# Two engines hand a tile back and forth: clips moved in VectorE's order, finishes moved in GpSimd's, and a clip through even and odd columns

## Chip, cores and metric

One NeuronCore of a Trainium2 chip runs the kernel. The metric is the device time of one execution in microseconds (us). Engines are called by their names or as in the profile: TensorE (PE, its weight loads PEld), VectorE (DVE), ScalarE (ACT), GpSimd (POOL), SyncE (SP, which here issues most DMAs).

## What is computed

Sixteen samples of 512 tokens x 512 channels go through two conditioned linear layers, each added to its input:

```python
U = (mu @ W_dec + b_dec).reshape(B, IN_DIM + 1, K)      # K = 30
param = einsum('bik,kj->bij', U, V)                     # a weight of rank 30 for each sample, and a bias
x = x + einsum('bsd,bde->bse', x, param[:, :-1]) + param[:, -1][:, None]

styles = w @ (affine_w * gain).T + affine_b
dcoefs = rsqrt(sum((weight * styles)**2) + 1e-8)
y = einsum('blc,oc->blo', x * styles, weight) * dcoefs
x = x + clip(y + bias, -256, 256)
```

All is float32 at the interface. `mu` and `w` are both the input `cond_512`, of 16 x 256.

## The kernel before

**Tiles.** A sample is 4 tiles of 128 tokens x 512 channels. A setup of some 70 us computes U for all samples, the styles and `dcoefs` (`d_all`, one row per sample, spread over the partitions). Samples 0 and 1 then overlap the setup and have steps written out by hand. `run_steps` runs samples 2 to 13 in a hardware loop of two samples a turn (`half` 0 and 1), and samples 14 and 15 behind it. Each engine has its own `step(turn, half, ...)`. Within a step the engine's order is that of the code, and semaphores alone tie the engines together.

**The second layer, tile by tile.** For tile t of a sample:

1. TensorE, `main_tile` (L804 to L806): 12 matmuls of 512 columns, three for each of four channel groups c, into one of two PSUM banks `y_ps`. The group c of tile 0 waits for `xm_lo` of that group. From tile 0 on, `main_tile(t)` also waits until the tile before the one ahead of it has been scaled, since that frees its bank.
2. VectorE, `scale_y` (L472): y = `y_ps` * `d_all`.
3. GpSimd, `add_bias` (L656): y = y + `bias_all`.
4. VectorE, `clip` (L478): y clipped in place to +-256.
5. GpSimd, `finish` (L663): x1 = x1 + y, and behind the fourth tile SyncE stores the sample.

**The first layer, for the sample after.** Behind tile 0 TensorE transposes the next sample's x (L752), ScalarE copies it (L303), `product_h` (L769) stands inside tile 1, ScalarE and VectorE form `h_stack` (L313, L316, L438), `add_rank` (L780) adds the rank-30 product to the transposes behind tile 2, and from its result ScalarE makes `xm_hi` (L323) and VectorE `xm_lo` (`split_x1`, L448), four instructions each, the operands of the next sample's main product. `rank_tile` (L788) makes the rank-30 product in token order, and VectorE's `make_x1` (L459) adds it to x. In `main_tile(0)` the rank tile 2 stands behind the third group, and waits until `make_x1` of tile 0 has emptied its bank.

**The order around the change.** VectorE's step of a sample was: `make_x1` 2 and 3, `clip` 3 of the sample before, `scale_y` 0, `clip` 0, `stack_h`, `scale_y` 1, `clip` 1, `scale_y` 2, `split_x1` (4), `make_x1` 0 and 1 of the next sample, `clip` 2, `scale_y` 3. GpSimd's was: `add_bias` 0, `finish` 3 of the sample before, `add_bias` 1, `finish` 0, `add_bias` 2, `finish` 1, `add_bias` 3, `finish` 2. In the last sample VectorE does bias, clip and finish itself (`end_whole_tile`, L579, L581, L583), the last tile in two halves of 256 columns (L625), and GpSimd only has `finish` 3 of sample 14 left. `clip` is also called in the setup, by `clip_first` for sample 0.

```python
def run_steps(eng, step):
    with eng.Fori(*TURNS) as turn:
        for half in range(2):
            step(turn, half, seen=2)
    for half in range(2):
        step(B // 2 - 1, half, seen=2, last=half == 1)
```

Of the kernel before, what the change touches and what calls it, by code (L numbers as in the profile page):

```python
# [22 lines left out]
ALU = mybir.AluOpType  # L23
# [5 lines left out]
def build(nc, x, cond, w_dec, b_dec, v_mat, weight, bias, affine_w, affine_b, out):  # L29
    B, S, C = x.shape  # L30
# [5 lines left out]
    CLAMP = 256.0  # L36
# [11 lines left out]
    NT = TT  # L48
# [3 lines left out]
    HALVES = (slice(0, C // 2), slice(C // 2, C))  # L52
    TILE_STEPS, HALF_STEPS = 3, 4

    ctx = ExitStack()
    with ctx:
        def sb(name, shape, dt=fp32):
            return ctx.enter_context(nc.sbuf_tensor(name, shape, dt))
# [33 lines left out]
        d_all = [sb(f"d_all{n}", [P, C]) for n in range(2)]  # L92
# [12 lines left out]
        y = sb("y", [P, NT, C])  # L105
# [17 lines left out]
        last_ps = (y_ps[1], r_ps)  # L123
# [42 lines left out]
        clipped = sem("clipped")  # L166
        out_ready = sem("out_ready")
        last_y_done = sem("last_y_done")
        last_step = sem("last_step")
# [244 lines left out]
        def _(eng):  # L414
# [37 lines left out]
            def make_x1(turn, half, t, seen):  # L452
                b = 2 * turn + half
                if t == 0 and seen >= 2:

                    eng.wait_ge(out_stored[half], 16 * turn)

                eng.wait_ge(rank_done, NT * b + t + 1)
                eng.tensor_tensor(x1[half][:, t, :], rank_ps[t % 2][:, :], x_in[half][:, t, :], ALU.add)\  # L459
                    .then_inc(x1_made, 1)  # L460

            def scale_y(turn, half, t, seen):
                n = NT * (2 * turn + half) + t
                if t == 0:

                    eng.wait_ge(d_loaded[half], 16 * (turn + 1))
                if seen >= 1:

                    eng.wait_ge(out_ready, n - NT + 1)

                eng.wait_ge(y_done, n + 1)
                eng.tensor_tensor(y[:, t, :], y_ps[t % 2][:, :], d_all[half][:, :], ALU.mult)\  # L472
                    .then_inc(y_scaled, 1)

            def clip(turn, half, t):

                eng.wait_ge(biased, NT * (2 * turn + half) + t + 1)
                eng.tensor_scalar(y[:, t, :], y[:, t, :], CLAMP, -CLAMP, ALU.min, ALU.max).then_inc(clipped, 1)  # L478


            for c in range(CT):
# [30 lines left out]
            for c in range(CT):  # L512
                last = eng.scalar_tensor_tensor(vt_lo[:, c, :], r_ps[:, c * P:(c + 1) * P],
                                                tab_all[:, 0, S0 + c:S0 + c + 1], vt_hi[:, c, :].bitcast(fp32),
                                                ALU.mult, ALU.subtract)
# [61 lines left out]
            def end_tile(half, t, cols, done):  # L577

                eng.tensor_tensor(y[:, t, cols], y[:, t, cols], bias_all[:, cols], ALU.add).then_inc(last_step, 1)  # L579
                eng.wait_ge(last_step, done + 1)  # L580
                eng.tensor_scalar(y[:, t, cols], y[:, t, cols], CLAMP, -CLAMP, ALU.min, ALU.max).then_inc(last_step, 1)  # L581
                eng.wait_ge(last_step, done + 2)
                eng.tensor_tensor(x1[half][:, t, cols], x1[half][:, t, cols], y[:, t, cols], ALU.add)\  # L583
                    .then_inc(last_step, 1)

            def end_whole_tile(half, t):

                eng.wait_ge(y_scaled, NT * (B - 1) + t + 1)
                eng.wait_ge(x1_made, NT * (B - 1) + t + 1)
                end_tile(half, t, slice(0, C), TILE_STEPS * t)  # L590

            def step(turn, half, seen, last=False):
                nxt, prev = (turn + half, 1 - half), (turn + half - 1, 1 - half)
                make_x1(turn, half, 2, seen)
                make_x1(turn, half, 3, seen)
                if seen >= 1:
                    clip(*prev, 3)
                scale_y(turn, half, 0, seen)
                if last:
                    end_whole_tile(half, 0)  # L600
                else:
                    clip(turn, half, 0)
                if not last:
                    stack_h(*nxt)
                scale_y(turn, half, 1, seen)
                if last:
                    end_whole_tile(half, 1)
                else:
                    clip(turn, half, 1)
                scale_y(turn, half, 2, seen)  # L610
                if last:
                    end_whole_tile(half, 2)
                if not last:
                    split_x1(*nxt)
                    make_x1(*nxt, 0, seen + 1)
                    make_x1(*nxt, 1, seen + 1)
                    clip(turn, half, 2)
                    scale_y(turn, half, 3, seen)
                if last:

                    eng.wait_ge(out_ready, NT * (B - 1))
                    for n, cols in enumerate(HALVES):

                        eng.wait_ge(last_y_done, n + 1)
                        eng.tensor_tensor(y[:, NT - 1, cols], last_ps[n][:, cols], d_all[half][:, cols], ALU.mult)\  # L625
                            .then_inc(last_step, 1)

                        eng.wait_ge(last_step, TILE_STEPS * (NT - 1) + HALF_STEPS * n + 1)
                        end_tile(half, NT - 1, cols, TILE_STEPS * (NT - 1) + HALF_STEPS * n + 1)

            run_steps(eng, step)

# [1 line left out]
        @block.gpsimd  # L634
        def _(eng):
            eng.memset(bdec_last[:, :, :], 0.0).then_inc(zeroed, 1)
            eng.memset(v_raw[:, :], 0.0).then_inc(zeroed, 1)
            eng.memset(cond_t[:, :, :], 0.0).then_inc(zeroed, 1)
            eng.memset(ident[:, :], 0.0).then_inc(ident_ready, 1)
            eng.wait_ge(ident_ready, 1)  # L640
            eng.affine_select(out=ident[:, :], in_=ident[:, :], compare_op=ALU.not_equal, fill=1.0,
                              base=0, pattern=[[-1, P]], channel_multiplier=1).then_inc(ident_ready, 1)
            eng.memset(ones[:, :], 1.0).then_inc(zeroed, 1)
            eng.memset(style_sq[:, :, :], 0.0).then_inc(zeroed, 1)
            eng.memset(u_all[:, :, :, :], 0.0).then_inc(zeroed, 1)

            eng.memset(dec_last4[:, :, :, :], 0.0).then_inc(last_ready, 1)
            eng.wait_ge(last_ready, 1)
            eng.wait_ge(last_loaded, 16)
            eng.tensor_copy(dec_last4[:, :, :, 0:K],  # L650
                            dec_last[:, :, :].unsqueeze(2).broadcast_to([P, MT, 4, K])).then_inc(last_ready, 1)

            def add_bias(turn, half, t):

                eng.wait_ge(y_scaled, NT * (2 * turn + half) + t + 1)
                eng.tensor_tensor(y[:, t, :], y[:, t, :], bias_all[:, :], ALU.add).then_inc(biased, 1)  # L656

            def finish(turn, half, t):
                b = 2 * turn + half

                eng.wait_ge(x1_made, NT * b + t + 1)
                eng.wait_ge(clipped, NT * b + t + 1)
                eng.tensor_tensor(x1[half][:, t, :], x1[half][:, t, :], y[:, t, :], ALU.add).then_inc(out_ready, 1)  # L663

            def step(turn, half, seen, last=False):
                if last:
                    finish(turn + half - 1, 1 - half, 3)
                    return
                add_bias(turn, half, 0)
                if seen >= 2:  # L670
                    finish(turn + half - 1, 1 - half, 3)
                for t in range(1, NT):
                    add_bias(turn, half, t)
                    finish(turn, half, t - 1)


            eng.wait_ge(d_loaded[0], 16)
            for t in range(NT):
                eng.wait_ge(first_y_kept, t + 1)
                eng.tensor_tensor(y[:, t, :], y[:, t, :], d_all[0][:, :], ALU.mult).then_inc(y_scaled, 1)  # L680
            eng.wait_ge(bias_loaded, 16)
            for t in range(NT):
                add_bias(0, 0, t)

            def first_x1(t):

                eng.wait_ge(first_rank_kept, t + 1)
                eng.tensor_tensor(x1[0][:, t, :], first_x[:, t, :], first_rank[:, t, :], ALU.add).then_inc(x1_made, 1)  # L688

            for t in range(NT):  # L690
                first_x1(t)
            for t in range(NT):
                finish(0, 0, t)
            step(0, 1, seen=1)
            run_steps(eng, step)


# [291 lines left out]
```

## Time and profile before

| | |
|---|---|
| median of 3 runs | 334.52 us (334.31 to 335.79) |
| the profiled execution: its own time / its span | 337.05 us / 334.9 us |
| PE, matmul busy | 303.6 us (91%) |
| DVE busy | 232.8 us (69%), 356 instructions |
| POOL busy | 166.7 us (50%), 142 instructions |
| ACT busy | 130.8 us (39%) |
| the 60 clips on DVE (L478) | 71.9 us, 1200 ns on average |
| chain that ended last | issue 45%; POOL 25%; DMA 13%; PE 6%; DVE 5% |

The span is the time from the first to the last instruction, and the execution's own time holds also what lies around it. Busy shares are means over the whole span, and say nothing yet of which engine a stage waits for. In the chain, "issue" is time for which the profile names no releaser. The rows further down are lines of a timeline: start in us from the span's start, duration in us, engine, line, operation, output <- inputs, form, count, and in brackets how long the engine sat idle before it and what ended that.

### The profile page before, as it was taken

The numbers are of one execution on the slowest core, as the hardware profiler recorded it, in microseconds if no ns is written. First come the engines' busy times: TensorE is split into PE (matmuls) and PEld (weight loads), VectorE is DVE, ScalarE is ACT, GpSimd is POOL, SyncE is SP. The second block draws the span as 40 slices with busy tenths as digits, with TensorE's granted clock in tenths as the row PEclk, the third lists the DMA queues.
The fourth block names the chain that finished last, engine by engine and source line by source line (L and its number), as shares of the span: only waits on it lengthen the run. The fifth ranks groups of instructions, "written<-read, shape, count | busy, mean of one in ns | idle before, by whom it ended". The sixth has DMA issues, their size and how long they took to land.

```text
span 334.9 us, 5551 instructions
## 1 busy us (share of the span) xinstructions
PE 303.6 (91%) x1931; PEld 227.4 (68%) x1931; DVE 232.8 (69%) x356; ACT 130.8 (39%) x277; POOL 166.7 (50%) x142
## 2 busy tenths in 40 slices
PE   2688997968899999999999999999999999999991
PEld 2654443846677777777777778787878787878661
DVE  0342100679496969797979787878787878787896
ACT  4582311484154243434343434343434343434200
POOL 4000000849645656565656565656565656666640
PEclk9989999879799999999999999999999999999997
DMA  6999999400514343333433343434342524252132
GB/s 189 351 384 391 386 390 367 154 9 1 194 59 145 139 141 143 142 140 133 149 137 145 125 157 125 157 125 157 117 164 110 172 110 172 103 179 94 66 150 101
DMA packets 17919, 55.85 MB, mean 167 GB/s; under 512 B 2088, under 2 KB 10620, under 8 KB 13940
## 3 DMA queue, kind: packets, MB, share of 16 engines
q1 hardware_dynamic: 17440, 55.43, 45.7%
q10 hardware_dynamic: 468, 0.28, 0.5%
q8 instruction: 7, 0.11, 0.1%
q14 instruction: 4, 0.03, 0.0%
HBM read 38.89 MB, written 16.81 MB: 166 GB/s over the span
## 4 chain that ended last, share of the span: by engine, by line
issue 45%; POOL 25%; DMA 13%; PE 6%; DVE 5%; SPq 2%; ACT 2%; POOLq 1%; DVEq 0%; ACTq 0%
POOL x L663 21%; DMA dec<-in_L_cond_W_dec_dram 13%; POOL y L656 3%; SPq L203 2%; DVE y L579 1%; DVE y L472 1%; PE y_ps L880 1%; PE y_ps L804 1%; PE y_ps L716 1%; ACT h_stack L313 1%; POOL x L688 1%; PE y_ps L805 1%; PE y_ps L806 1%; DVE y L581 1%; DVE y L478 1%
## 5 line engine op out<-in xcount | busy, mean ns | idle before, releaser
L656 POOL TENSOR_TENSOR y<-y,bias_all 128x512 f32<-128x512 f32 x60 | 77.2, 1288 | 94.8 <-DVE y L472 94.8
L804 PE MATMUL y_ps<-w_hi,xm_hi 128*128 128x512 f32 x236 | 98.5, 417 | 6.6 <-DVE xm_lo L448 3.3
L478 DVE TENSOR_SCALAR y<-y 128x512 f32<-128x512 f32 x60 | 71.9, 1200 | 39.2 <-POOL y L656 39.2
L806 PE MATMUL y_ps<-w_hi,xm_lo 128*128 128x512 f32 x236 | 93.8, 398 | 0.0
L805 PE MATMUL y_ps<-w_lo,xm_hi 128*128 128x512 f32 x236 | 93.7, 397 | 0.0
L663 POOL TENSOR_TENSOR x<-x,y 128x512 f32<-128x512 f32 x60 | 77.9, 1301 | 0.4 <-DVE y L478 0.4
L303 ACT ACTIVATE xt<-xt_ps 128x512 f32<-128x512 f32 x64 | 33.5, 602 | 80.4 <-PE xt_ps L752 80.4
L804 PEld LDWEIGHTS y_ps<-w_hi,xm_hi 128*128 128x128 f32 x236 | 45.0, 190 | 25.7 <-issue 8.9
L806 PEld LDWEIGHTS y_ps<-w_hi,xm_lo 128*128 128x128 f32 x236 | 44.8, 190 | 10.8
L805 PEld LDWEIGHTS y_ps<-w_lo,xm_hi 128*128 128x128 f32 x236 | 45.1, 191 | 7.9
L323 ACT ACTIVATE xm_hi<-xt_ps,tab 128x512 fp32r<-128x512 f32 x60 | 36.6, 689 | 31.3 <-PE xt_ps L780 31.2
L448 DVE SCALAR_TENSOR_TENSOR xm_lo<-xt_ps,tab,xm_hi 128x512 fp32r<-128x512 f32 x60 | 40.9, 735 | 1.3 <-ACT xm_hi L323 1.3
L472 DVE TENSOR_TENSOR y<-y_ps,d_all 128x512 f32<-128x512 f32 x59 | 40.2, 681 | 0.4
L313 ACT ACTIVATE h_stack<-h_ps,tab 32x128 fp32r<-32x128 f32 x56 | 20.2, 361 | 32.6 <-PE h_ps L769 31.5
L680 POOL TENSOR_TENSOR y<-y,d_all 128x512 f32<-128x512 f32 x4 | 5.0, 1282 | 52.2 <-DMA d_all<-d_dram 52.2
L752 PE MATMUL xt_ps<-ident,x_in 128*128 128x128 f32 x240 | 28.8, 272 | 0.0
L752 PEld LDWEIGHTS xt_ps<-ident,x_in 128*128 128x128 f32 x240 | 27.2, 140 | 1.8
L459 DVE TENSOR_TENSOR x<-r_ps,x_in 128x512 f32<-128x512 f32 x30 | 20.2, 674 | 2.2 <-PE r_ps L788 2.2
L438 DVE SCALAR_TENSOR_TENSOR h_stack<-h_ps,tab,h_stack 32x128 fp32r<-32x128 f32 x56 | 19.5, 348 | 2.4 <-ACT h_stack L313 1.3
L459 DVE TENSOR_TENSOR x<-h_ps,x_in 128x512 f32<-128x512 f32 x30 | 20.2, 675 | 0.9 <-PE h_ps L788 0.9
L716 PE MATMUL y_ps<-dec,cond_t 128*32 128x510 f32 (+1 forms) x128 | 16.2, 585 | 4.7 <-DMA dec<-in_L_cond_W_dec_dram 4.7
L523 DVE TENSOR_TENSOR u_all<-y_ps,bdec_col 128x256 f32<-128x256 f32 (+1 forms) x6 | 3.1, 577 | 23.7 <-PE y_ps L880 23.7
(128 smaller groups left out, 270.6 us busy)
## 6 DMA issues: line engine op xcount, KB each, us to landing
x_in<-in_x_dram SPq DMA_DIRECT2D x15, 1024.0 KB, 6.6
out_dram<-x SPq DMA_DIRECT2D x15, 1024.0 KB, 4.5
dec<-in_L_cond_W_dec_dram SPq DMA_DIRECT2D x14, 1020.0 KB, 14.2
d_all<-d_dram SPq DMA_DIRECT2D x16, 256.0 KB, 3.0
dec<-in_L_cond_W_dec_dram SPq DMA_DIRECT2D x2, 540.0 KB, 11.7
x_in<-in_L_cond_weight_dram SPq DMA_DIRECT2D x1, 1024.0 KB, 8.2
x<-in_x_dram SPq DMA_DIRECT2D x1, 1024.0 KB, 11.6
out_dram<-x SPq DMA_DIRECT2D x3, 256.0 KB, 2.5
```

What stands on the lines that cost most here:

```text
L303: eng.activation(xt[half][:, c, :], xt_ps[:, c, :], ACT.Identity).then_inc(xt_kept, 1)
L323: eng.activation(xm_hi[half][:, c, :], xt_ps[:, c, :], ACT.Identity, scale=tab[half][:, S0 + c:S0 + c + 1]).then_inc(xm_hi_done, 1)
L448: eng.scalar_tensor_tensor(xm_lo[half][:, c, :], xt_ps[:, c, :], tab[half][:, S0 + c:S0 + c + 1], xm_hi[half][:, c, :].bitcast(fp32), ALU. ...
L459: eng.tensor_tensor(x1[half][:, t, :], rank_ps[t % 2][:, :], x_in[half][:, t, :], ALU.add)\
L472: eng.tensor_tensor(y[:, t, :], y_ps[t % 2][:, :], d_all[half][:, :], ALU.mult)\
L478: eng.tensor_scalar(y[:, t, :], y[:, t, :], CLAMP, -CLAMP, ALU.min, ALU.max).then_inc(clipped, 1)
L656: eng.tensor_tensor(y[:, t, :], y[:, t, :], bias_all[:, :], ALU.add).then_inc(biased, 1)
L663: eng.tensor_tensor(x1[half][:, t, :], x1[half][:, t, :], y[:, t, :], ALU.add).then_inc(out_ready, 1)
L752: last = eng.matmul(xt_ps[:, c, t * P:(t + 1) * P], (source or x_in[half])[:, t, c * P:(c + 1) * P], ident[:, :], is_transpose=True, start ...
L804: eng.matmul(bank, xm_hi[half][:, c, toks], w_hi[:, c, :], start=c == 0, stop=False)
L805: eng.matmul(bank, xm_hi[half][:, c, toks], w_lo[:, c, :], start=False, stop=False)
L806: last = eng.matmul(bank, xm_lo[half][:, c, toks], w_hi[:, c, :], start=False, stop=c == CT - 1)
```

## The change

Three edits. VectorE's `clip` goes through a view of the tile as 2 x 256 elements, the even columns and then the odd ones. In VectorE's `step`, `scale_y` 0 is moved ahead of `make_x1` 3 and of `clip` 3 of the sample before, and `scale_y` 3 ahead of `clip` 2; the last sample's branch is written apart. In GpSimd's `step`, `finish` of a tile is issued ahead of `add_bias` of the next tile, no longer behind it. The steps written out for sample 1 on VectorE keep their order; on GpSimd sample 1 goes through `step`, and so gets the new one.

```diff
-                eng.tensor_scalar(y[:, t, :], y[:, t, :], CLAMP, -CLAMP, ALU.min, ALU.max).then_inc(clipped, 1)
+                pairs = y[:, t, :].rearrange("p (n a) -> p a n", a=2)
+                eng.tensor_scalar(pairs, pairs, CLAMP, -CLAMP, ALU.min, ALU.max).then_inc(clipped, 1)
...
                 make_x1(turn, half, 2, seen)
+                scale_y(turn, half, 0, seen)
                 make_x1(turn, half, 3, seen)
-                if seen >= 1:
-                    clip(*prev, 3)
-                scale_y(turn, half, 0, seen)
...
+                clip(*prev, 3)
+                if not last:
                     clip(turn, half, 0)
-                if not last:
                     stack_h(*nxt)
-                scale_y(turn, half, 1, seen)
...
+                    scale_y(turn, half, 1, seen)
                     clip(turn, half, 1)
...
+                    scale_y(turn, half, 2, seen)
                     split_x1(*nxt)
                     make_x1(*nxt, 0, seen + 1)
                     make_x1(*nxt, 1, seen + 1)
+                    scale_y(turn, half, 3, seen)
                     clip(turn, half, 2)
-                    scale_y(turn, half, 3, seen)
...
+                end_whole_tile(half, 0)
+                for t in range(1, NT - 1):
+                    scale_y(turn, half, t, seen)
+                    end_whole_tile(half, t)
...
-                for t in range(1, NT):
-                    add_bias(turn, half, t)
-                    finish(turn, half, t - 1)
+                for t in range(NT - 1):
+                    finish(turn, half, t)
+                    add_bias(turn, half, t + 1)
```

How the instructions stand on VectorE, in the loop, from `make_x1` 0 and 1 of the second sample of a turn (x_1) to its `clip` 0. L459 is `make_x1`, L472 `scale_y`, L478 (L479 in the changed kernel) `clip`; REGISTER_ALU rows compute semaphore values.

```order
-L478 TENSOR_SCALAR y<-y 128x512
 L472 TENSOR_TENSOR y<-y_ps,d_all 128x512
+L479 TENSOR_SCALAR y<-y 128x2x256
 L459 TENSOR_TENSOR x_1<-r_ps,x_in 128x512
-L459 TENSOR_TENSOR x_1<-h_ps,x_in 128x512
-L478 TENSOR_SCALAR y<-y 128x512
 L469 REGISTER_ALU
 L472 TENSOR_TENSOR y<-y_ps,d_all 128x512
-L478 TENSOR_SCALAR y<-y 128x512
+L459 TENSOR_TENSOR x_1<-h_ps,x_in 128x512
+L479 TENSOR_SCALAR y<-y 128x2x256 x2
```

The first `scale_y` (tile 3 of the sample before) now stands ahead of `clip` 2, the second (tile 0) ahead of `make_x1` 3, and `clip` 3 and `clip` 0 follow each other.

GpSimd at the start of a turn, before: L656 is `add_bias`, L663 with x_1 is `finish` 3 of the sample before, with x_0 the sample's own.

```order
L656 TENSOR_TENSOR y<-y,bias_all 128x512
L661 ISA
L663 TENSOR_TENSOR x_1<-x_1,y 128x512
L655 REGISTER_ALU
L656 TENSOR_TENSOR y<-y,bias_all 128x512
L663 TENSOR_TENSOR x_0<-x_0,y 128x512
```

The same place in the changed kernel, where these lines are L652 and L659:

```order
L652 TENSOR_TENSOR y<-y,bias_all 128x512
L657 ISA
L659 TENSOR_TENSOR x_1<-x_1,y 128x512
L659 TENSOR_TENSOR x_0<-x_0,y 128x512
L651 REGISTER_ALU
L652 TENSOR_TENSOR y<-y,bias_all 128x512
```

`finish` 0 has moved ahead of `add_bias` 1, and so on for each tile after it; the number of instructions is the same.

## Rows read from the trace of the kernel before

**Rows 1.** The profile's page, busy time of the engines.

```profile
PE 303.6 (91%) x1931; PEld 227.4 (68%) x1931; DVE 232.8 (69%) x356; ACT 130.8 (39%) x277; POOL 166.7 (50%) x142
```

**Rows 2.** Timeline of VectorE, one sample's period (tile 3 of sample 13 to that of 14).

```profile
300.78 0.68 DVE L472 TENSOR_TENSOR y<-y_ps,d_all 128x512 f32<-128x512 f32 x1
...
302.86 1.50 DVE L478 TENSOR_SCALAR y<-y 128x512 f32<-128x512 f32 x1 [0.21 <-POOL y L656]
...
307.88 1.44 DVE L438 SCALAR_TENSOR_TENSOR h_stack<-h_ps,tab,h_stack 32x128 fp32r<-32x128 f32 x4
309.35 0.69 DVE L472 TENSOR_TENSOR y<-y_ps,d_all 128x512 f32<-128x512 f32 x1
...
312.87 0.68 DVE L472 TENSOR_TENSOR y<-y_ps,d_all 128x512 f32<-128x512 f32 x1
313.47 2.71 DVE L448 SCALAR_TENSOR_TENSOR xm_lo<-xt_ps,tab,xm_hi 128x512 fp32r<-128x512 f32 x4
316.11 0.67 DVE L459 TENSOR_TENSOR x<-r_ps,x_in 128x512 f32<-128x512 f32 x1
...
317.30 0.41 DVE L478 TENSOR_SCALAR y<-y 128x512 f32<-128x512 f32 x1
317.63 0.68 DVE L472 TENSOR_TENSOR y<-y_ps,d_all 128x512 f32<-128x512 f32 x1
```

**Rows 3.** Timeline of GpSimd beside the first rows of it.

```profile
301.53 1.29 POOL L656 TENSOR_TENSOR y<-y,bias_all 128x512 f32<-128x512 f32 x1 [2.22 <-DVE y L472]
302.78 1.29 POOL L663 TENSOR_TENSOR x<-x,y 128x512 f32<-128x512 f32 x1
```

**Rows 4.** Timeline of TensorE, last matmul of sample 14 and tile 0 of 15.

```profile
313.74 0.39 PE L806 MATMUL y_ps<-w_hi,xm_lo 128*128 128x512 f32 x1
314.35 0.47 PE L804 MATMUL y_ps<-w_hi,xm_hi 128*128 128x512 f32 x1 [0.23 <-DVE xm_lo L448]
314.67 0.39 PE L805 MATMUL y_ps<-w_lo,xm_hi 128*128 128x512 f32 x1
...
316.29 0.40 PE L806 MATMUL y_ps<-w_hi,xm_lo 128*128 128x512 f32 x1
316.83 0.50 PE L788 MATMUL r_ps<-v_stat,h_stack 96*128 96x512 f32 x1
317.17 0.40 PE L804 MATMUL y_ps<-w_hi,xm_hi 128*128 128x512 f32 x1
```

**Rows 5.** Timeline of TensorE, first matmul of sample 2, and of sample 3.

```profile
95.35 0.40 PE L804 MATMUL y_ps<-w_hi,xm_hi 128*128 128x512 f32 x1
...
112.16 0.47 PE L804 MATMUL y_ps<-w_hi,xm_hi 128*128 128x512 f32 x1 [0.45 <-DVE xm_lo L448]
```

**Rows 6.** Timeline of ScalarE, sample 15's `xm_hi`.

```profile
310.22 2.43 ACT L323 ACTIVATE xm_hi<-xt_ps,tab 128x512 fp32r<-128x512 f32 x4 [2.35 <-PE xt_ps L780]
```

**Rows 7.** Groups by form over the span: count | busy us, mean ns | idle before.

```profile
L303 ACT ACTIVATE xt<-xt_ps 128x512 f32<-128x512 f32 x64 | 33.5, 602 | 80.4 <-PE xt_ps L752 80.4
L523 DVE TENSOR_TENSOR u_all<-y_ps,bdec_col 128x256 f32<-128x256 f32 x5 | 2.9, 612 | 23.7 <-PE y_ps L880 23.7
L288 ACT ACTIVATE y<-y_ps 128x512 f32<-128x512 f32 x2 | 2.0, 1097 | 1.4 <-PE y_ps L725 1.4
L625 DVE TENSOR_TENSOR y<-y_ps,d_all 128x256 f32<-128x256 f32 x1 | 0.4, 417 | 0.0
```

**Rows 8.** Timeline of VectorE and TensorE at the hand-written start.

```profile
78.51 4.33 DVE L478 TENSOR_SCALAR y<-y 128x512 f32<-128x512 f32 x3
...
84.69 0.79 PE L804 MATMUL y_ps<-w_hi,xm_hi 128*128 128x512 f32 x1 [2.07 <-DVE y L472]
```

**Rows 9.** Timeline of GpSimd and VectorE at the end.

```profile
321.35 1.28 POOL L663 TENSOR_TENSOR x<-x,y 128x512 f32<-128x512 f32 x1 [0.43 <-DVE y L478]
...
324.29 0.68 DVE L472 TENSOR_TENSOR y<-y_ps,d_all 128x512 f32<-128x512 f32 x1
```

More of the change, by code:

```diff
@@ L594, in step @@
                 make_x1(turn, half, 2, seen)
+                scale_y(turn, half, 0, seen)
                 make_x1(turn, half, 3, seen)
-                if seen >= 1:
-                    clip(*prev, 3)
-                scale_y(turn, half, 0, seen)
-                if last:
-                    end_whole_tile(half, 0)
-                else:
+                clip(*prev, 3)
+                if not last:
                     clip(turn, half, 0)
-                if not last:
                     stack_h(*nxt)
-                scale_y(turn, half, 1, seen)
-                if last:
-                    end_whole_tile(half, 1)
-                else:
+                    scale_y(turn, half, 1, seen)
                     clip(turn, half, 1)
[L610 to L613, printed above, removed]
+                    scale_y(turn, half, 2, seen)
                     split_x1(*nxt)
@@ L616, in step @@
                     make_x1(*nxt, 1, seen + 1)
+                    scale_y(turn, half, 3, seen)
                     clip(turn, half, 2)
-                    scale_y(turn, half, 3, seen)
[L619 to L629, printed above, removed]
+                    return
+                end_whole_tile(half, 0)
+                for t in range(1, NT - 1):
+                    scale_y(turn, half, t, seen)
+                    end_whole_tile(half, t)
+                eng.wait_ge(out_ready, NT * (B - 1))
+                for n, cols in enumerate(HALVES):
+                    eng.wait_ge(last_y_done, n + 1)
+                    eng.tensor_tensor(y[:, NT - 1, cols], last_ps[n][:, cols], d_all[half][:, cols], ALU.mult)\
+                        .then_inc(last_step, 1)
+                    eng.wait_ge(last_step, TILE_STEPS * (NT - 1) + HALF_STEPS * n + 1)
+                    end_tile(half, NT - 1, cols, TILE_STEPS * (NT - 1) + HALF_STEPS * n + 1)
             run_steps(eng, step)
```

## Prediction

> **What bounds the kernel now.** I read the busy shares first, then each engine's timeline over one sample's period, then TensorE's gaps. The page has TensorE at 91% and VectorE at 69% [rows 1]; read alone, that makes TensorE the bound and the change worthless. The timelines say otherwise. VectorE's `scale_y` 3 stands at 300.78 and at 317.63: a period of 16.85 us [rows 2]. TensorE's first matmul of a sample stands at 112.16 and, twelve samples on, at 314.35, which is 16.85 us again [rows 4, 5]. TensorE does not fill it. Its matmuls of 512 columns start 0.23 us apart (314.67 to 316.29 in seven steps), but sample 15's first one starts 0.61 behind the one ahead, where it waits for `xm_lo`, and the next 0.32 later; the rank tile at 316.83 starts 0.54 behind, held by `make_x1`, and the next 0.34 later [rows 4]. That is 0.38 + 0.09 + 0.31 + 0.11 = 0.89 us a sample. **Without these waits TensorE would need 15.96.**
>
> What sets 16.85 is a closed chain of VectorE and GpSimd. `scale_y` 3 at 300.78 releases `add_bias` 3 at 301.53, and that ends at 302.82, upon which `clip` 3 can start, at 302.86 [rows 2, 3]. The clip then takes 1.50 us, where the one at 317.30 takes 0.41. The difference is GpSimd: it has just begun `finish` 2 at 302.78, which ends at 304.07, and the clip ends 0.29 after that. VectorE and GpSimd exclude each other here: a clip issued while GpSimd works waits for the end of that instruction. Behind `clip` 3 the same pattern of scale, bias and held clip comes for tile 0, then `stack_h`, then the pattern for tile 1, then `scale_y` 2 and `split_x1`, on whose first result TensorE waits. In this order VectorE stands twice idle for a bias and three times in a clip held by a finish that nobody needs yet.
>
> **Edit 1, the order.** The number of instructions is unchanged, and no DMA moves. The new chain, from the start of `split_x1` to the next one, with VectorE's start-to-start times (its next instruction starts some 0.08 before the printed end of the one ahead): `split_x1` 2.64; two `make_x1` 1.19 and `scale_y` 3 0.60; `clip` 2 now finds GpSimd waiting for it, so 0.41, and 0.14 to GpSimd (its start at 321.35, behind a clip) [rows 2, 9]; `finish` 2 and `add_bias` 3, 1.25 each [rows 3]; then `add_bias` 0, which was already released because `scale_y` 0 has moved ahead, 1.29, while `clip` 3 waits behind it; the clip slips in and costs 0.20; `finish` 3 1.29, with `clip` 0 held behind it, 0.20; `stack_h` 1.47; `scale_y` 1 to GpSimd 0.75; `add_bias` 1 1.33; `clip` 1, again with GpSimd waiting, 0.34; `scale_y` 2 0.60. The sum is **14.95 us**, under TensorE's 15.96. So the chain stops being the bound and TensorE becomes it.
>
> Is something else late then? `xm_lo` needs `xm_hi`, whose first of four is done at 310.22 + 0.69 = 310.9 [rows 6], and that hangs on TensorE's own `add_rank`. Undisturbed, sample 15's first matmul would stand at 313.74 + 0.23 = 313.97. So `split_x1` can start 3.07 ahead of it, and its first result comes 2.3 ahead of the need; the first `make_x1` ends 2.64 + 0.67 behind its start, at +0.24, and rank tile 2 is due nine matmuls in, at +2.07. The chain's own slack is 1.0 a sample. GpSimd has eight instructions of 1.29, 10.3 us of 15.96, and waits for `clip` 1 and 2 now; its idle time covers that. The store of a sample and the load behind it on SyncE's queue hang on `finish` 3, which now ends some 7 us behind the next sample's first matmul (it was 322.63 - 314.35 = 8.3 [rows 9]), so they are no later.
>
> Samples 3 to 15 gain: twelve periods x 0.89 = 10.7. The one from 95.35 to 112.16 is 16.81 [rows 5]; its inner waits come ahead of the new order, so I count 0.7 of its 0.85. Together **-11.4**.
>
> **Edit 2, the last sample.** There VectorE works alone and is the bound: from `scale_y` 1 at 324.29 on nothing changes. Before, that is 314.35 + 9.94. Now: `split_x1` from -3.07 (against the first matmul), + 2.64 + 1.19 + 0.60 + `clip` 2 and hand-over 0.55 + 1.25 + 1.29 + 0.04 + `clip` 3 and hand-over 0.55 + `finish` 3 1.28, and `scale_y` 1 comes 1.66 behind the end of that finish (324.29 against 322.63) [rows 9]: +7.98. Gain **-2.0**.
>
> **Edit 3, the view.** No row has a clip of even and odd columns. What it could do: keep the fast form or leave it, and pay for the step. The clip takes 0.41 us for 512 columns, and `scale_y`, with a PSUM and an SBUF input, 0.68 [rows 2]: so the clip moves two columns at a time and, as shown, excludes GpSimd. By the Trainium skill ("VectorE: DVE Perf Modes", § What auto-detection actually checks) an instruction of one source, SBUF to SBUF, runs on two ports whenever its outermost dimension is even, whatever the inner step; 2 x 256 would keep both the pace and the exclusion. The 0.41 of the contiguous clip agrees; no row shows the strided one.
>
> The price of the step is bounded by two rows. VectorE's strided write in L523 takes 612 ns for 256 elements, where the contiguous L625 takes 417: 0.2 us per 256. ScalarE's strided write in L288 takes 1097 for 512, L303 602: 0.97 ns an element, and on both the read and the write side of 256 steps that would be 0.5 us [rows 7]. A step of two is no wide hop, so zero is the other end. I take 0.1, between zero and the nearest row of the same engine. With four clips in the chain it comes to 14.95 + 0.4 = 15.35, still under 15.96: free in the loop. At the end two clips make -1.8 of the -2.0. At the start three clips of sample 0 fill 78.51 to 82.84, each held by GpSimd, and TensorE waits 2.07 us for the `scale_y` behind them [rows 8]: +0.3, and 0.1 for the clip ahead of them.
>
> **Sum: -11.4 - 1.8 + 0.4 = -12.8 us.** Against the profiled execution that is 337.05 to 324.3 (its span 334.9 to 322.1). It ran 2.5 above the median of the runs; from 334.52 the same sum gives **321.7 us**. The measurement can tell about 0.5% from no change, 1.7 us.
>
> **Rivals.**
> - *One port and no lock.* The view might leave the fast form: then a clip takes some 0.68, and no longer waits for GpSimd. The loop stays TensorE's. The start gains: three clips take 3 x 0.60 in place of 4.33, so TensorE's wait of 2.07 goes, and perhaps its slow matmuls behind it (0.79 at 84.69 against 0.47 at 314.35), another 1 to 1.5. The end loses 0.5 of the -2.0. About 318.5. For it: a step of two is what would most plausibly break a fast form; against it, the source, the destination and their count are as they were.
> - *A dear step.* With 0.25 to 0.4 more per clip and the lock kept, the chain is 15.95 to 16.55, and what it is over 15.96 first eats `split_x1`'s lead of 2.3 us. At 0.25 the loop keeps its 11.4, the start pays 1.0 and the end keeps 1.5: 322.7. At 0.4 the loop loses 13 x 0.59 - 2.3 = 5.4, the start 1.6, and the end turns to +1.0: 331. The Trainium skill speaks for it ("Vector Engine (DVE) Microarchitecture Reference", § 5.2 Measured stream behaviour on trn2): a port keeps its rate only for runs of two adjacent words, and all three streams hopping took 1.98 ns a column against 1.054, by which, as an estimate, a clip would take 0.24 more, and the whole some 322.6. No row here shows a step of two.
> - *Slower.* The same mechanism at the upper bound of 0.5 per clip: the chain is 14.95 + 2.0 = 16.95, longer than today's, so the loop loses 13 x 0.99 - 2.3 = 10.6 of its 11.4; the start pays 2.0 and the end 1.2. That is +2.4, 336.9. It decides from some 0.48 us on. Against it: that is ScalarE's price, doubled.
> - *TensorE is not free at 15.96.* The loop's jump or a late transfer could be hidden in today's waits. Against it: VectorE passes the loop's end without a gap, and every sample's period is the same. If a third of the gain went, 325.5.
>
> **How the numbers follow.** Forecast 0.50, one port 0.25, dear step 0.12, TensorE's hidden wait 0.08, slower 0.05. The range takes in the forecast with its step at 0 and 0.2 (321.3 to 322.6), the one-port case and the lower part of the dear step: 317.5 to 325.5. Faster by over 0.5% (below 332.8) holds in all but the last case and the far end of the dear step: 0.93; within 0.5% 0.03; slower 0.04.
>
> **What would show each step.** A period of about 16.0 between TensorE's first matmuls, with 0.23 at the boundary and at rank tile 2. `clip` 1 and 2 short, with GpSimd waiting for them; `clip` 3 and 0 held by `add_bias` 0 and `finish` 3 (0.41 to 0.6 with long ones beside it: two ports; all near 0.7: one port). `split_x1` some 3 us ahead of the first matmul. Sample 0's three clips at 4.3 or more, or near 2. I am wrong if TensorE still waits on L448 in each sample, or if the clips alone come to over 0.6 us free of GpSimd and the period stays above 16.3.

## The result and the profile after

The changed kernel takes **321.67 us** (median of 4 runs, 320.14 to 323.83) against 335.15 for the kernel before (334.31 to 336.92): a ratio of 0.9596, 95% interval 0.9524 to 0.9667, or 13.5 us less. A second set in the experiments gave 320.96 us and 0.9589 (0.9552 to 0.9626).

The page of the changed kernel, after: busy time, the chain that ended last, and the clips' group:

```profile
span 320.0 us, 5551 instructions
...
PE 295.9 (92%) x1931; PEld 230.1 (72%) x1931; DVE 205.1 (64%) x356; ACT 130.6 (41%) x277; POOL 168.0 (52%) x142
...
PE 75%; DMA 9%; DVE 7%; ACT 2%; SPq 2%; POOL 2%; issue 1%; DVEq 0%; ACTq 0%; POOLq 0%
...
L479 DVE TENSOR_SCALAR y<-y 128x512 f32<-128x512 f32 x60 | 41.3, 709 | 18.8 <-POOL y L652 18.7
```

TensorE's busy share barely moves (91 to 92% [rows 1]), and yet the kernel's bound has changed hands: the chain that ended last was 25% GpSimd and 6% TensorE, with 45% for which the profile names nobody, and is now 75% TensorE. VectorE is busy 27.7 us less with the same 356 instructions: its 60 clips went from 71.9 us to 41.3, and the rest rose by 2.9. A busy time that holds waits for a shared resource is no measure of work.

Over the twelve periods from sample 3's first matmul to sample 15's, first before and then after:

```profile
core 0: us, PE busy (x) PEld busy (x) DVE busy (x) ACT busy (x) POOL busy (x), PEclk, DMA share, GB/s
112.16:314.35 202.19, 197.97 (x1248) 153.48 (x1249) 164.94 (x241) 82.01 (x178) 121.68 (x97) 1.00 0.37 135
109.63:301.71 192.08, 192.08 (x1249) 155.72 (x1248) 140.90 (x241) 81.95 (x178) 122.39 (x96) 1.00 0.39 142
```

TensorE's matmuls now cover the whole of this stretch. Its granted clock is 1.00 (the 2.4 GHz level) in both, so the 10.1 us between them is not a matter of the clock.

TensorE's timeline, which answers to [rows 4]: the second row is sample 15's first matmul, the fifth is rank tile 2 of the same sample:

```profile
301.48 0.40 PE L802 MATMUL y_ps<-w_hi,xm_lo 128*128 128x512 f32 x1
301.71 0.40 PE L800 MATMUL y_ps<-w_hi,xm_hi 128*128 128x512 f32 x1
301.95 0.40 PE L801 MATMUL y_ps<-w_lo,xm_hi 128*128 128x512 f32 x1
...
303.58 0.40 PE L802 MATMUL y_ps<-w_hi,xm_lo 128*128 128x512 f32 x1
303.81 0.40 PE L784 MATMUL r_ps<-v_stat,h_stack 96*128 96x512 f32 x1
304.05 0.40 PE L800 MATMUL y_ps<-w_hi,xm_hi 128*128 128x512 f32 x1
```

No gap is left: 0.23 or 0.24 us at every place that had 0.32 to 0.61. Sample 3's first matmul stands at 109.63, so that twelve periods take 301.71 - 109.63 = 192.08, **16.01 us each** (it was 16.85).

VectorE's timeline over one period, which answers to [rows 2]:

```profile
286.51 0.68 DVE L472 TENSOR_TENSOR y<-y_ps,d_all 128x512 f32<-128x512 f32 x1
287.11 0.42 DVE L479 TENSOR_SCALAR y<-y 128x512 f32<-128x512 f32 x1
288.24 0.69 DVE L459 TENSOR_TENSOR x<-r_ps,x_in 128x512 f32<-128x512 f32 x1 [0.71 <-PE r_ps L784]
289.04 0.69 DVE L472 TENSOR_TENSOR y<-y_ps,d_all 128x512 f32<-128x512 f32 x1
289.65 0.68 DVE L459 TENSOR_TENSOR x<-h_ps,x_in 128x512 f32<-128x512 f32 x1
290.25 1.83 DVE L479 TENSOR_SCALAR y<-y 128x512 f32<-128x512 f32 x2
293.82 1.52 DVE L438 SCALAR_TENSOR_TENSOR h_stack<-h_ps,tab,h_stack 32x128 fp32r<-32x128 f32 x4 [1.74 <-ACT h_stack L313]
295.37 0.69 DVE L472 TENSOR_TENSOR y<-y_ps,d_all 128x512 f32<-128x512 f32 x1
297.48 0.43 DVE L479 TENSOR_SCALAR y<-y 128x512 f32<-128x512 f32 x1 [1.41 <-POOL y L652]
297.82 0.68 DVE L472 TENSOR_TENSOR y<-y_ps,d_all 128x512 f32<-128x512 f32 x1
298.68 2.73 DVE L448 SCALAR_TENSOR_TENSOR xm_lo<-xt_ps,tab,xm_hi 128x512 fp32r<-128x512 f32 x4 [0.18 <-ACT xm_hi L323]
301.32 0.68 DVE L459 TENSOR_TENSOR x<-r_ps,x_in 128x512 f32<-128x512 f32 x1
301.92 0.68 DVE L459 TENSOR_TENSOR x<-h_ps,x_in 128x512 f32<-128x512 f32 x1
302.52 0.68 DVE L472 TENSOR_TENSOR y<-y_ps,d_all 128x512 f32<-128x512 f32 x1
```

and GpSimd's beside it:

```profile
287.67 1.30 POOL L659 TENSOR_TENSOR x<-x,y 128x512 f32<-128x512 f32 x1 [3.08 <-DVE y L479]
288.93 2.53 POOL L652 TENSOR_TENSOR y<-y,bias_all 128x512 f32<-128x512 f32 x2
291.89 2.58 POOL L659 TENSOR_TENSOR x<-x,y 128x512 f32<-128x512 f32 x2 [0.43 <-DVE y L479]
...
298.05 1.30 POOL L659 TENSOR_TENSOR x<-x,y 128x512 f32<-128x512 f32 x1 [0.61 <-DVE y L479]
```

Read these for who waits. VectorE now waits for TensorE (0.71) and, through ScalarE, for what hangs on TensorE (1.74 for `h_stack`, 0.18 for `xm_hi`): it is ahead, and `split_x1` starts at 298.68, 3.03 before the matmul that needs it. The clips of tiles 2 and 1 take 0.42 and 0.43, with GpSimd waiting for them (3.08 and 0.61). The row of two clips, `clip` 3 and `clip` 0, takes 1.83 for both, to 292.08: the first waits for `add_bias` 0, which ends at 291.46. The second must have begun when GpSimd's `finish` 3 starts at 291.89, since the pair ends 0.19 behind that start: it is not held. That is not what the prediction had.

By stage, from the profiled executions: up to sample 3's first matmul 112.16 before and 109.63 after; the twelve periods 202.19 and 192.08; from sample 15's first matmul to the end 20.55 and 18.29. The first of these differences, 2.53, has two parts. Sample 2's first matmul stands at 95.35 before and at 93.43 after: these 1.92 are not the change's, since the kernel with the view alone, below, has the old order and reaches it at 92.89. From there to sample 3's first matmul it is 16.81 before, 16.82 with the view alone and 16.20 after: 0.61 is the change's. The change is thus worth 0.61 + 10.11 + 2.26 = 13.0 us of this pair of profiles, near the 13.5 between the medians.

### The profile page after: what moved, and what is told of

It reads as the page before. It is cut to its first block, busy times and chain, and to the rows that moved or that the text cites. A ratio compares the mean times of both kernels' runs of the same rounds, so it can differ in the third digit from the quotient of the medians.

```text
span 320.0 us, 5551 instructions
## 1 busy us (share of the span) xinstructions
PE 295.9 (92%) x1931; PEld 230.1 (72%) x1931; DVE 205.1 (64%) x356; ACT 130.6 (41%) x277; POOL 168.0 (52%) x142
## 3 DMA queue, kind: packets, MB, share of 16 engines
HBM read 38.89 MB, written 16.81 MB: 174 GB/s over the span
## 4 chain that ended last, share of the span: by engine, by line
PE 75%; DMA 9%; DVE 7%; ACT 2%; SPq 2%; POOL 2%; issue 1%; DVEq 0%; ACTq 0%; POOLq 0%
PE y_ps L800 16%; PE y_ps L802 16%; PE y_ps L801 15%; DMA dec<-in_L_cond_W_dec_dram 9%; PE xt_ps L748 7%; PE h_ps L765 4%; PE xt_ps L776 4%; PE y_ps L712 3%; PE r_ps L784 2%; PE h_ps L784 2%; SPq L203 2%; PE xt_ps L800 1%; DVE y L472 1%; DVE xm_lo L448 1%; PE xt_ps L802 1%
## 5 line engine op out<-in xcount | busy, mean ns | idle before, releaser
L659 POOL TENSOR_TENSOR x<-x,y 128x512 f32<-128x512 f32 x60 | 78.2, 1314 | 61.5 <-DVE y L479 61.5
L800 PE MATMUL y_ps<-w_hi,xm_hi 128*128 128x512 f32 x236 | 96.8, 410 | 3.6 <-DVE y L472 2.1
L652 POOL TENSOR_TENSOR y<-y,bias_all 128x512 f32<-128x512 f32 x60 | 77.1, 1296 | 20.6 <-DVE y L472 20.6
L479 DVE TENSOR_SCALAR y<-y 128x512 f32<-128x512 f32 x60 | 41.3, 709 | 18.8 <-POOL y L652 18.7
L802 PEld LDWEIGHTS y_ps<-w_hi,xm_lo 128*128 128x128 f32 x236 | 44.7, 189 | 10.7
L472 DVE TENSOR_TENSOR y<-y_ps,d_all 128x512 f32<-128x512 f32 x59 | 40.5, 687 | 1.2
L459 DVE TENSOR_TENSOR x<-r_ps,x_in 128x512 f32<-128x512 f32 x30 | 20.6, 686 | 10.6 <-PE r_ps L784 10.6
L459 DVE TENSOR_TENSOR x<-h_ps,x_in 128x512 f32<-128x512 f32 x30 | 20.5, 682 | 0.6 <-PE h_ps L784 0.6
L776 PE MATMUL xt_ps<-h_stack,v_stat 96*128 96x512 f32 x60 | 16.6, 397 | 1.5 <-ACT h_stack L316 1.4
```

What stands on the lines that cost most here:

```text
L479: eng.tensor_scalar(pairs, pairs, CLAMP, -CLAMP, ALU.min, ALU.max).then_inc(clipped, 1)
L800: eng.matmul(bank, xm_hi[half][:, c, toks], w_hi[:, c, :], start=c == 0, stop=False)
L802: last = eng.matmul(bank, xm_lo[half][:, c, toks], w_hi[:, c, :], start=False, stop=c == CT - 1)
```

## The experiments

All ratios are to the kernel before on the same chip, with 95% intervals. Beside them the same three stages, from each profile: start (to sample 3's first matmul), loop (twelve periods), end. What each kernel changes is said where its expectation stands.

| run | us | ratio | start | loop | end |
|---|---|---|---|---|---|
| view_only | 334.35 | 0.9989 (0.9958 to 1.0021) | 109.7 | 202.2 | 20.6 |
| order_only | 321.31 | 0.9598 (0.9560 to 0.9635) | 109.4 | 192.1 | 18.3 |
| dve_only | 320.72 | 0.9597 (0.9554 to 0.9640) | 107.9 | 192.3 | 18.6 |
| pool_only | 321.43 | 0.9594 (0.9554 to 0.9634) | 110.0 | 192.1 | 18.2 |
| before_extra | 358.81 | 1.0726 (1.0680 to 1.0773) | 116.8 | 218.6 | 21.3 |
| order_extra | 333.17 | 0.9938 (0.9905 to 0.9970) | 114.4 | 196.0 | 21.0 |
| short_finish | 319.28 | 0.9549 (0.9514 to 0.9585) | 107.5 | 192.1 | 17.6 |
| start_first | 319.95 | 0.9571 (0.9528 to 0.9613) | 107.3 | 192.1 | 18.3 |
| after_again | 320.96 | 0.9589 (0.9552 to 0.9626) | 108.8 | 192.1 | 18.3 |
| start_again | 319.98 | 0.9548 (0.9509 to 0.9586) | 108.0 | 192.1 | 18.3 |
| start_plain | 319.97 | 0.9564 (0.9526 to 0.9602) | 107.1 | 192.1 | 18.3 |
| extra_at_1 | 323.14 | 0.9646 (0.9597 to 0.9694) | 111.6 | 192.1 | 19.4 |

The loop's figure repeats to 0.1 us where the code is the same, the start's does not. Sample 2's first matmul stands at 91.68 in dve_only, 93.23 in order_only, 93.86 in pool_only, 95.35 in the kernel before and 95.36 in extra_at_1, though VectorE's code up to there is the same in these five. Sample 0's three clips take anything from 3.26 to 4.33 in these traces, and TensorE's mean granted clock up to there is 0.98 in dve_only and 0.93 in the last three; what is cause and what effect in this is not shown. The period from sample 2 to 3 does repeat: 16.2 in every kernel with a new order. So a question about the loop is best put to the loop's stage, not to the whole time.

**Which edit does it?** Four kernels, measured side by side. First the view alone, put into the kernel before:

```diff
-                eng.tensor_scalar(y[:, t, :], y[:, t, :], CLAMP, -CLAMP, ALU.min, ALU.max).then_inc(clipped, 1)
+                pairs = y[:, t, :].rearrange("p (n a) -> p a n", a=2)
+                eng.tensor_scalar(pairs, pairs, CLAMP, -CLAMP, ALU.min, ALU.max).then_inc(clipped, 1)
```

> The kernel before with the clip through even and odd columns, nothing else. If the view keeps the fast form (my theory): free clips 0.42 to 0.43 us in place of 0.41, held ones still 1.50, period between samples 16.85, time within 0.4% of the kernel before (333.5 to 336). If the view were what lets the two engines pass each other in this order: no clip over 0.75, period near 16, time 318 to 323.

The clips of this kernel on VectorE by themselves (min/median/max ns):

```profile
L479 DVE TENSOR_SCALAR y<-y x60: 411/1500/1514, 74.9 to 317.3; 128x512 f32<-128x512 f32 x60
```

In the kernel before that row reads 406/1499/1521. The view costs nothing and gives nothing that can be measured (0.9958 to 1.0021): its free clips still take 0.41, and the others are still held by GpSimd. Then the changed kernel without the view:

```diff
-                pairs = y[:, t, :].rearrange("p (n a) -> p a n", a=2)
-                eng.tensor_scalar(pairs, pairs, CLAMP, -CLAMP, ALU.min, ALU.max).then_inc(clipped, 1)
+                eng.tensor_scalar(y[:, t, :], y[:, t, :], CLAMP, -CLAMP, ALU.min, ALU.max).then_inc(clipped, 1)
```

> The changed kernel with the clip through the plain 512 columns: both order edits without the view. If the order does all the work: period 16.0, time as the changed kernel, ratio to before 0.955 to 0.965. If the view has a share of the gain: a ratio above 0.97, with VectorE behind TensorE's need.

It has the whole gain: the order does it. Now that kernel with GpSimd's old order,

```diff
-                for t in range(NT - 1):
-                    finish(turn, half, t)
-                    add_bias(turn, half, t + 1)
+                for t in range(1, NT):
+                    add_bias(turn, half, t)
+                    finish(turn, half, t - 1)
```

> VectorE's new order with GpSimd's old one and the plain clip. By the chain of VectorE and GpSimd, summed from the rows of before, the loop takes 15.1 us without TensorE (scale 3, bias 3, a held clip 2, make_x1, scale 0, bias 0, clips 3 and 0, stack_h, scale 1, bias 1, a clip held by finish 0, scale 2), under TensorE's 15.96: so this edit alone gives nearly all, 321 to 324. If the two edits add up, each with half: 327 to 330.

and the kernel before with GpSimd's new order alone, the same lines the other way round:

> GpSimd's new order with VectorE's old one and the plain clip. The chain sums to 15.4 us (clip 2, finish 2, bias 3, a free clip 3, scale 0, bias 0, clip 0 held by finish 3, stack_h, scale 1, bias 1, a free clip 1, scale 2), under 15.96: this edit alone also gives nearly all, 320.5 to 324, with only clip 0 at 1.5 us. If the two edits add up: 327 to 330. If finishing first only lengthens the chain, since finish 2 now stands ahead of bias 3: 335 or more.

**Each alone has the whole gain.** The rows of dve_only show how it differs inside: behind `split_x1` at 249.95, `clip` 3 is held in part (0.85), `clip` 0 and `clip` 1 in full (1.48 and 1.50).

```profile
249.95 2.71 DVE L448 SCALAR_TENSOR_TENSOR xm_lo<-xt_ps,tab,xm_hi 128x512 fp32r<-128x512 f32 x4
...
256.62 0.85 DVE L478 TENSOR_SCALAR y<-y 128x512 f32<-128x512 f32 x1
258.65 1.48 DVE L478 TENSOR_SCALAR y<-y 128x512 f32<-128x512 f32 x1 [1.18 <-POOL y L651]
...
263.94 1.50 DVE L478 TENSOR_SCALAR y<-y 128x512 f32<-128x512 f32 x1 [1.41 <-POOL y L651]
```

Why that does not matter: in this trace a sample's first matmul stands at 252.18, 2.2 us behind the start of `split_x1`; in order_only the lead is 3.0. In pool_only, as was expected, `clip` 0 alone is held (1.49). The two times are 320.72 (0.3 under what was expected) and 321.43. Either edit takes the chain from 16.85 to under TensorE's 16.0, and what it is under that is not time. In their effect on the time the two edits are substitutes. The rival that they add up (327 to 330 for each) fell for both, and in pool_only the one that `finish` ahead of the next bias lengthens the chain (335 or more).

**Is the long clip a wait for GpSimd?** GpSimd's `finish` on one column, in the kernel before; it leaves out the final addition in the other 511 columns for samples 0 to 14:

```diff
-                eng.tensor_tensor(x1[half][:, t, :], x1[half][:, t, :], y[:, t, :], ALU.add).then_inc(out_ready, 1)
+                eng.tensor_tensor(x1[half][:, t, 0:1], x1[half][:, t, 0:1], y[:, t, 0:1], ALU.add).then_inc(out_ready, 1)
```

> The kernel before with GpSimd's finish on 1 column of 512: it leaves out the final addition for samples 0 to 14 in the other 511 columns. If the clip's 1.50 us is a wait for finish to end: clips 0.41, or little over with the short op, no clip at 1.5, chain 16.85 - 3 x 1.07 = 13.6, so period 16.0 and, with the start's clips no longer held, 318 to 322. If the 1.50 us has another cause (the bias just written, the semaphore): clips stay at 1.5 and the period at 16.85.

`clip` 0 and `clip` 1 of one sample in the loop, and below them the short `finish` that has just started when `clip` 0 is issued:

```profile
258.06 0.43 DVE L478 TENSOR_SCALAR y<-y 128x512 f32<-128x512 f32 x1 [1.40 <-POOL y L656]
...
263.34 0.43 DVE L478 TENSOR_SCALAR y<-y 128x512 f32<-128x512 f32 x1 [1.41 <-POOL y L656]
```

```profile
257.99 0.19 POOL L663 TENSOR_TENSOR x<-x,y 128x1 f32<-128x1 f32 x1
```

VectorE's order is the old one, the bias has just been written as ever, and the clips take 0.43. Only the length of GpSimd's instruction beside them has changed. The hold is shown, and taking it away is a third way to the 16.0.

**Who sets the pace before and after?** The same extra VectorE work ahead of every clip, in the kernel before and in order_only:

```diff
+                eng.tensor_scalar(u_rows[:, t * C:(t + 1) * C], y[:, t, :], CLAMP, -CLAMP, ALU.min, ALU.max)
                 eng.tensor_scalar(y[:, t, :], y[:, t, :], CLAMP, -CLAMP, ALU.min, ALU.max).then_inc(clipped, 1)
```

> The kernel before with a second clip's worth of VectorE work ahead of each clip (the same instruction, written to unused columns of u_rows). If the chain of VectorE and GpSimd sets the period: four more instructions of 0.34 in it, 16.85 + 1.36 = 18.2 us, and with sample 0's three clips (1 to 4 us) 334.5 + 19 to 22 = 353 to 357. If TensorE set it: within 1% of before.

The loop went from 202.2 to 218.6, which is 1.37 us a period for four instructions of 0.34: every microsecond of VectorE's work in the old chain is time. The total missed the expected 353 to 357 on the far side, because the start lost 7.0 (against view_only), more than the 1 to 4 counted.

> The same extra work put into order_only. If TensorE is the bound there and the chain has slack (13.6 us measured without VectorE's waits, 15.0 with the extra work): the period stays 16.0, and only start and end pay, 323 to 327. If the chain of VectorE and GpSimd still set the period: 16.0 + 1.36, 340 or more.

**This expectation missed.** The loop takes 196.0, a period of 16.36 between samples 4 and 15 (310.37 - 130.38 over eleven), and start and end are 5.0 and 2.7 longer than in order_only. The rows of one period show how:

```profile
284.54 1.48 DVE L478 TENSOR_SCALAR u_rows<-y 128x512 f32<-128x512 f32 x1 [0.92 <-POOL y L652]
285.94 0.41 DVE L479 TENSOR_SCALAR y<-y 128x512 f32<-128x512 f32 x1
286.28 0.41 DVE L478 TENSOR_SCALAR u_rows<-y 128x512 f32<-128x512 f32 x1
286.61 1.52 DVE L479 TENSOR_SCALAR y<-y 128x512 f32<-128x512 f32 x1
```

```profile
286.50 1.34 POOL L659 TENSOR_TENSOR x<-x,y 128x512 f32<-128x512 f32 x1 [0.76 <-DVE y L479]
```

`clip` 3 (L479 here; L478 is the extra instruction) ends at 286.35 and so releases `finish` 3. The extra instruction ahead of `clip` 0 gives GpSimd the time to start it, at 286.50, and `clip` 0, at 286.61, is held and takes 1.52. In the changed kernel `clip` 0 follows `clip` 3 at once and escapes. The expectation's chain of 13.6 was too low as well: order_only's period without VectorE's waits for ScalarE (1.75 and 0.19) is 14.07. That is 15.4 with the extra work, still under 16.0, so it does not explain the miss. My theory for it: not the 1.36 us of work, but the place of 0.34 of it. So the same amount, all ahead of `clip` 1, in order_only:

```diff
+                if t == 1 and not (isinstance(turn, int) and turn == 0):
+                    for k in range(4):
+                        eng.tensor_scalar(u_rows[:, k * C:(k + 1) * C], y[:, t, :], CLAMP, -CLAMP, ALU.min, ALU.max)
```

> order_only with the same extra VectorE work per sample as order_extra (four instructions of 0.34 us), but all of it ahead of clip 1, so that clips 3 and 0 still follow each other with nothing between. If order_extra's period of 16.38 came from clip 0 being caught by finish 3 (which the extra work ahead of clip 0 let in), the chain here is 14.07 + 1.36 = 15.4 and the period stays 16.0: 320.5 to 323. If it is the amount of VectorE work that counts: a period of 16.4 and 326 to 333.

```profile
261.20 1.83 DVE L481 TENSOR_SCALAR y<-y 128x512 f32<-128x512 f32 x2 [0.91 <-POOL y L654]
```

The pair of clips takes 1.83 as in the changed kernel, and the loop 192.1: with 1.36 us more work a sample on VectorE the period is 16.0, as without it. TensorE is the bound after the change, and the escape of `clip` 0 is worth about 1 us of the chain (16.36 against 14.07 + 1.36). The time is 323.14, just over the 320.5 to 323 that were expected, with an end 1.1 longer; its start of 111.6 has order_only's code up to sample 2, and lies within the spread named above.

**A version that may be faster still.** With the loop TensorE's, what is left of VectorE's is start and end. At the start TensorE waits for sample 1's `scale_y` 0 behind three held clips of sample 0 [rows 8]. In the changed kernel:

```diff
-            for t in range(1, NT):
-                clip_first(t)
-
             eng.wait_ge(x1_made, NT)
             make_x1(0, 1, 0, 1)
             make_x1(0, 1, 1, 1)
+            clip_first(1)
             scale_y(0, 1, 0, 1)
+            clip_first(2)
+            clip_first(3)
             make_x1(0, 1, 2, 1)
```

> The changed kernel with sample 1's two make_x1 and scale_y 0 moved ahead of sample 0's last clips (clip 1 ahead of the scale, clips 2 and 3 behind it). If TensorE's 2.07 us wait at the start is only VectorE's order and goes straight into the time: TensorE starts tile 2 of sample 1 without a wait, 319 to 320.5, ratio to before 0.950 to 0.957. If something else holds TensorE there (finish of sample 0 tile 0, which scale_y 0 waits for): 321 to 322.

It was then measured more often beside the changed kernel, and beside itself with the plain clip:

> The changed kernel once more, as the measure for the others of this call: ratio to before 0.957 to 0.963, 320.5 to 322.

> start_first with more rounds beside the changed kernel. If the removed wait at the start (TensorE idle 0.6 to 2.1 us there in the traces so far) goes into the time: 1.0 to 2.5 us under after_again. If the start's spread between executions hides it or something behind it takes it back: within 0.5 us.

> start_first with the clip through the plain 512 columns. The view is worth nothing by view_only (free clips 0.41 to 0.43, held ones 1.50 in both): within 0.3% of start_again. If the view helps where clips and finishes alternate, as in the new order: over 1 us slower than start_again.

TensorE's wait for L472 there, 2.08 us in one profile of the changed kernel and 0.79 in the other, is gone from all three. The time is 319.95, 319.98 and 319.97 against 321.67 and 320.96: 0.98 us less where the two ran side by side, just short of the 1.0 to 2.5 that were expected. The intervals of the ratios overlap (0.9509 to 0.9586 against 0.9552 to 0.9626), so 0.3% is likely and not established. With the view or without it the time is the same, which settles the view a second time, in the new order.

## The prediction, step by step

**The bound, and where the gain goes: as predicted.** The chain of VectorE and GpSimd set 16.85, TensorE sets 16.01 now. The predicted 15.96 was made of matmuls 0.23 apart; the excess of 0.05 makes twelve periods 0.6 us longer, so the term of 10.7 measured 10.1. The period from sample 2 to 3 gave 0.61 for the 0.7. The median is 321.67 for a forecast of 321.7, but that closeness is luck: the loop gave 0.6 less than its term and the period ahead of it 0.1 less, the end gave 0.5 more, the 0.4 charged to the start for the view did not come, and the kernel before ran at 335.15 this time in place of 334.52.

**The sum of the new chain: a step that missed.** "`finish` 3 1.29, with `clip` 0 held behind it, 0.20" did not happen. `finish` 3 has to wait for `clip` 3, VectorE needs only some 0.3 for `clip` 0, and GpSimd's start came 0.43 after the end of `add_bias` 0. So `clip` 0 slips in. The period less VectorE's waits for ScalarE, 16.01 - 1.74 - 0.18 = 14.1 us, is what the chain takes, not 14.95 or the 15.35 of the forecast. It had no consequence for the time, since all are under 16.0; order_extra, where the hold does happen, shows that with 1.36 us more work it has one.

**The view: right in kind, too dear in price.** It keeps the two-column pace and the hold, as the forecast had it. The price of 0.1 us per clip measured 0.00 to 0.02. The row that it leant on, L523, was a poor neighbour: its inputs are read through permuted views too, so that its 0.2 us is not the price of the write alone. By the Trainium skill ("Vector Engine (DVE) Microarchitecture Reference", § 5.2 Measured stream behaviour on trn2) non-adjacent words should have cost the clip's streams rate; the free clips at 0.41 to 0.43 us for 512 columns in view_only show none of it at a step of two. The same skill's condition for the two-port mode ("VectorE: DVE Perf Modes", § What auto-detection actually checks), that the outermost dimension be even, agrees with them.

**The end: under-sized.** Predicted -1.8, measured 18.29 against 20.55, -2.26. `scale_y` 1 of the last sample stands 309.37 - 301.71 = 7.66 behind the first matmul, where +7.98 and two dearer clips had been summed. The rows after, VectorE's and then GpSimd's:

```profile
306.26 0.43 DVE L479 TENSOR_SCALAR y<-y 128x512 f32<-128x512 f32 x1
306.60 0.68 DVE L580 TENSOR_TENSOR y<-y,bias_all 128x512 f32<-128x512 f32 x1
307.32 1.40 DVE L582 TENSOR_SCALAR y<-y 128x512 f32<-128x512 f32 x1
...
309.37 0.68 DVE L472 TENSOR_TENSOR y<-y_ps,d_all 128x512 f32<-128x512 f32 x1
```

```profile
306.83 1.60 POOL L659 TENSOR_TENSOR x<-x,y 128x512 f32<-128x512 f32 x1 [0.60 <-DVE y L479]
```

VectorE's bias gets in 0.23 ahead of GpSimd's `finish` 3, and it is now GpSimd that is held (1.60 in place of 1.28 [rows 9]); the clip behind is held in turn (1.40). Before, the bias came 0.49 behind that `finish`, and was held:

```profile
321.84 1.34 DVE L579 TENSOR_TENSOR y<-y,bias_all 128x512 f32<-128x512 f32 x1
```

The step that failed is the term of 1.66 from the end of `finish` 3 to `scale_y` 1. It took the old sequence over, in which `scale_y` 0 stands between `clip` 3 and the bias and lets `finish` go first; but the change moves that `scale_y` away. `scale_y` 1 now stands 0.94 behind the end of `finish` 3 (309.37 against 308.43).

**The start: +0.4 predicted for the view, nothing measured that can be told from its spread.** Up to sample 2's first matmul the profiled pair differs by 1.9 us, and view_only shows that the old order has that lower figure too. Sample 0's three clips took 3.84 in the profile after and 3.49 in view_only: neither the 4.3 or more nor the near 2 that the prediction named as signs.

**The rivals.** One port and no lock: fell with view_only (held clips at 1.50). A dear step and the slower case: fell with the free clips at 0.41. TensorE not free at 15.96: 0.05 us of truth in it.

**Small slips in its sums.** By its own terms a step at 0 gives 321.1 and one at 0.2 gives 322.3 (it has 321.3 and 322.6), and 0.25 gives 322.6 (it has 322.7). Neither the forecast nor the ends of the range hang on them.

## What to carry to other kernels

A long instruction on one engine whose short twin stands a few rows away is a wait in disguise: look at what the neighbouring engine had just started. Where two engines hand a tile back and forth, add up the closed chain over one period and compare it with the busiest engine's work without its gaps: the gain of any edit ends where the two are equal, so that two edits, each enough, do not add. And order the work so that what nobody needs yet is not started just ahead of what somebody waits for; a third of a microsecond of work between two clips cost 0.9 us of the chain here.

## What was not expected of the hardware

The exclusion goes both ways, and is decided by who starts first. Clips on VectorE (0.41 us free) are held by GpSimd's two-input instruction and end 0.29 us behind it (304.36 against 304.07 [rows 2, 3]). VectorE's bias of two SBUF inputs held GpSimd's `finish` in the last sample (1.60 against 1.28), and had itself been held before (1.34 us at L579, 0.68 now). `scale_y` and `make_x1`, with one input in PSUM, stayed at 0.67 to 0.69 in all traces, beside GpSimd too. By the Trainium skill ("SBUF — State Buffer", § Who interferes with whom) the pair of ports is locked for a whole instruction by two-port clips and by instructions with two SBUF inputs against a GpSimd read; the rows agree in each of these cases.
